# An LSTM decoder step with the low half of h formed by one scan instruction

### Which function is being tuned?

```python
def step(carry, xw):
    h, c = carry
    z = xw + h @ U
    i, f, g, o = jnp.split(z, 4, axis=-1)
    i = jax.nn.sigmoid(i)
    f = jax.nn.sigmoid(f)
    g = jnp.tanh(g)
    o = jax.nn.sigmoid(o)
    c = f * c + i * g
    h = o * jnp.tanh(c)
    return ((h, c), h)
...
    latent = jnp.concatenate([h_fwd, h_bwd], axis=-1)
    rep = jnp.broadcast_to(latent[:, None, :], (x.shape[0], x.shape[1], 2 * H))
    dec = _lstm(rep @ Wd + bd, Ud, return_sequences=True)
    return dec @ Wo + bo
...
h = h + _L0_attn_ref(_layernorm(h, axis=-1), ...)
h = h + _L0_ffn_ref(_layernorm(h, axis=-1), ...)
```

### Which lines change?

A scan runs along the free axis and computes state = state * a + or - b, element by element. Here a lies in PSUM (dec_mul) and b in SBUF (dec_sub), in triples for each of the 8 columns: a = (0, o, tanh c), b = (-s, -s, ha) with s = 0.5 * H_SCALE. The state goes through s, s * o + s (which is osc) and osc * tanh c - ha, which is hb; every third element of the scan's output is hb. ScalarE writes o and tanh c straight into dec_mul; ha is written into dec_sub and read from there by TensorE with a stride of three. osc and ha are still formed by instructions of their own. Full h is formed after the scan and ahead of the feed-forward piece. TensorE runs the high part of gate o after the low part of the other three. scaled_o stands ahead of cell. The feed-forward pieces sit at other steps u, the gelu's polynomial takes one VectorE instruction instead of two, and the pieces of the tail change their order.

```diff
@@ -178,6 +178,8 @@
         H = [sb(f"H{d}", [128, B]) for d in range(2)]
         ha = [sb(f"ha{d}", [128, B], F16) for d in range(2)]
         hb = [sb(f"hb{d}", [128, B], F16) for d in range(2)]
+        dec_sub = sb("dec_sub", [128, 3 * B], F16)
+        dec_out = sb("dec_out", [128, 3 * B], F16)
         zc = sb("zc", [128, 32])
         zcs = [sb(f"zcs{p}", [128, 32], F16) for p in range(2)]
         hist = sb("hist", [128, CC])
...
@@ -272,8 +273,15 @@
         HIGH_AT, LOW_AT = 85, 97
 
         tc = [p_x0[:, B * (1 + d):B * (2 + d)] for d in range(2)]
+        dec_mul = p_x[0][:, 2 * B:5 * B]
         z_bank = (zA, p_a)
         o_bank = (zB, p_small)
+
+        def third(ap, k):
+            return ap.rearrange("p (b k) -> p b k", k=3)[:, :, k]
+
+        dec_o, dec_tc = third(dec_mul, 1), third(dec_mul, 2)
+        dec_ha, dec_hb = third(dec_sub[:, :], 2), third(dec_out[:, :], 2)
 
         def own(i, rows=HALF):
             return wrow[0:rows, i * HALF * B:(i + 1) * HALF * B].rearrange("p (t b) -> p t b", b=B)
...
@@ -808,22 +816,24 @@
                     elif first and g == 3:
                         last.then_inc(L["zo"][d], 1)
 
-            def recur(d, net, t, par):
+            def recur(d, net, t, par, h_high=None, h_low=None):
 
                 def high(g):
                     for part in (Ua, Ul):
-                        mm(z(g, d, par), U(part, net, g), ha[d][:, :], start=False)
+                        mm(z(g, d, par), U(part, net, g), ha[d][:, :] if h_high is None else h_high, start=False)
 
                 def low(g):
-                    return mm(z(g, d, par), U(Ua, net, g), hb[d][:, :], start=False)
+                    return mm(z(g, d, par), U(Ua, net, g), hb[d][:, :] if h_low is None else h_low, start=False)
 
                 pe.wait_ge(L["ha"][d], t + 1)
-                for g in range(4):
+                for g in range(4 if h_high is None else 3):
                     high(g)
                 pe.wait_ge(L["hb"][d], t + 1)
                 for g in range(3):
                     last = low(g)
                 last.then_inc(L["zgfi"][d], 1)
+                if h_high is not None:
+                    high(3)
                 low(3).then_inc(L["zo"][d], 1)
 
             def enc_body(c, ahead, extra=None):
...
@@ -1087,15 +1101,17 @@
                         act.wait_ge(S["cen"], 2 + q)
                         act.activation(sqT[:, c * CC:c * CC + CC], p_t[0:D, 0:CC], ACT.Square).then_inc(S["sq"], 1)
 
-            def step(d, t, par, zp):
+            def step(d, t, par, zp, out=None):
                 act.wait_ge(L["zgfi"][d], t + 1)
                 act.activation(G[d][:, par, 1:4, :], z_bank[d][:, zp * 3 * B:(zp + 1) * 3 * B].rearrange("p (g b) -> p g b", g=3),
                                ACT.Tanh, scale=Z_ACT).then_inc(L["gates"][d], 1)
                 act.wait_ge(L["zo"][d], t + 1)
-                act.activation(G[d][:, par, 4, :], o_bank[d][:, zp * B:(zp + 1) * B], ACT.Tanh,
+                if out is not None:
+                    act.wait_ge(L["hfull"][d], t)
+                act.activation(G[d][:, par, 4, :] if out is None else dec_o, o_bank[d][:, zp * B:(zp + 1) * B], ACT.Tanh,
                                scale=Z_ACT).then_inc(L["ogate"][d], 1)
                 act.wait_ge(L["cell"][d], t + 1)
-                act.activation(tc[d], G[d][:, 1 - par, 0, :], ACT.Tanh, scale=0.5).then_inc(L["tanhc"][d], 1)
+                act.activation(tc[d] if out is None else out, G[d][:, 1 - par, 0, :], ACT.Tanh, scale=0.5).then_inc(L["tanhc"][d], 1)
 
             def enc_body(c, extra=None):
                 for u in range(CH_T):
...
@@ -1111,33 +1127,33 @@
 
             def mlp(u, k):
 
-                if u == 1:
+                if u == 2:
                     act.wait_ge(S["fcen"], k + 1)
                     act.activation(sq[:, :], p_small[0:D, 0:CC], ACT.Square).then_inc(S["fsq"], 1)
                     act.copy(cen[:, :], p_small[0:D, 0:CC]).then_inc(S["cenc"], 1)
-                elif u == 7:
+                elif u == 9:
                     act.wait_ge(S["u_mm"], 2 * k + 2)
-                    act.activation(usq[:, :], p_b[:, 0:256], ACT.Square).then_inc(S["usq"], 1)
-                elif u == 8:
-                    act.wait_ge(S["r_mm"], k + 1)
-                    act.copy(wrow[:, bass.ds(k * CC, CC)], p_a[:, 256:256 + CC]).then_inc(S["wrow"], 1)
-                elif u == 9:
+                    act.activation(usq[:, :], p_b[:, 0:256], ACT.Square, scale=GELU_C ** 0.5).then_inc(S["usq"], 1)
+                elif u == 11:
                     act.wait_ge(S["uin2"], k + 1)
                     act.activation(uth[:, :], uin2[:, :], ACT.Tanh, scale=GELU_S).then_inc(S["uth"], 1)
                 elif u == 12:
+                    act.wait_ge(S["r_mm"], k + 1)
+                    act.copy(wrow[:, bass.ds(k * CC, CC)], p_a[:, 256:256 + CC]).then_inc(S["wrow"], 1)
+                elif u == 15:
                     act.wait_ge(S["ab_mm"], k + 1)
                     act.copy(ab[:, bass.ds(k * 128, 128)], p_x1[:, CC:2 * CC]).then_inc(S["ab"], 1)
 
             def dec_body(k, behind):
                 for u in range(CH_T):
-                    step(0, k * CH_T + (T + u), u % 2, 0)
+                    step(0, k * CH_T + (T + u), u % 2, 0, dec_tc)
                     if behind:
                         mlp(u, k - 1)
 
             dec_body(0, False)
             with act.Fori(1, CHUNKS) as k:
                 dec_body(k, True)
-            for u in range(CH_T):
+            for u in (2, 9, 12, 11, 15):
                 mlp(u, CHUNKS - 1)
             store(act, 1)
             store(act, 3)
...
@@ -1486,10 +1502,10 @@
                 v.scalar_tensor_tensor(G[d][:, 1 - par, 0, :], prod[d][:, 0, :], 0.5, prod[d][:, 1, :], ALU.mult,
                                        ALU.add).then_inc(L["cell"][d], 1)
 
-            def scaled_o(d, t, par):
+            def scaled_o(d, t, par, o=None):
 
                 v.wait_ge(L["ogate"][d], t + 2)
-                v.tensor_scalar(osc[d][:, :], G[d][:, par, 4, :], 1.0, 0.5 * H_SCALE, ALU.add,
+                v.tensor_scalar(osc[d][:, :], G[d][:, par, 4, :] if o is None else o, 1.0, 0.5 * H_SCALE, ALU.add,
                                 ALU.mult).then_inc(L["osc"][d], 1)
 
             def state_high(d, t, h_out):
...
@@ -1503,6 +1519,18 @@
 
                 v.wait_ge(L["hfull"][d], t + 1)
                 v.tensor_tensor(hb[d][:, :], h_out, ha[d][:, :], ALU.subtract).then_inc(L["hb"][d], 1)
+
+            def decoder_state(t):
+
+                v.wait_ge(L["tanhc"][0], t + 1)
+                v.wait_ge(L["osc"][0], t + 1)
+                v.tensor_tensor(dec_ha, osc[0][:, :], dec_tc, ALU.mult).then_inc(L["ha"][0], 1)
+                v.wait_ge(L["ha"][0], t + 2)
+                v.tensor_tensor_scan(dec_out[:, :], dec_mul, dec_sub[:, :], 0.0, ALU.mult, ALU.subtract).then_inc(L["hb"][0], 1)
+
+            def decoder_full(h_out):
+
+                v.tensor_tensor(h_out, osc[0][:, :], dec_tc, ALU.mult).then_inc(L["hfull"][0], 1)
 
             def enc_body(c, ahead, extra=None):
 
...
@@ -1540,9 +1568,12 @@
                                    A("bd").rearrange("p (g o) -> p g o", o=1).broadcast_to([128, 4, B]), ALU.mult,
                                    ALU.add).then_inc(S["zc"], 1)
             v.memset(G[0][:, 0, 0, :], 0.0).then_inc(S["zc"], 1)
-            v.memset(ha[0][:, :], 0.0).then_inc(S["zc"], 1)
-            v.memset(hb[0][:, :], 0.0).then_inc(S["zc"], 1)
-            v.wait_ge(S["zc"], 4)
+            v.memset(dec_ha, 0.0).then_inc(S["zc"], 1)
+            v.memset(dec_out[:, :], 0.0).then_inc(S["zc"], 1)
+            v.memset(third(dec_sub[:, :], 0), -0.5 * H_SCALE).then_inc(S["zc"], 1)
+            v.memset(third(dec_sub[:, :], 1), -0.5 * H_SCALE).then_inc(S["zc"], 1)
+            v.memset(dec_mul, 0.0).then_inc(S["zc"], 1)
+            v.wait_ge(S["zc"], 7)
             v.tensor_copy(zcs[0][:, :], zc[:, :]).then_inc(S["zcs"], 1)
             v.wait_ge(S["zcs"], 1)
             v.tensor_tensor(zcs[1][:, :], zc[:, :], zcs[0][:, :], ALU.subtract).then_inc(S["zcs"], 1)
...
@@ -1566,24 +1597,20 @@
                     v.wait_ge(S["varp"], 2 * k + 2)
                     v.tensor_scalar(rstd[:, :].bitcast(I32), ru[:, :].bitcast(I32), -1.0, ROOT_MAGIC, ALU.mult,
                                     ALU.add).then_inc(S["vseed"], 1)
-                elif u == 5:
+                elif u == 6:
                     v.wait_ge(S["fbc"], k + 1)
                     v.wait_ge(S["cenc"], k + 1)
                     v.tensor_tensor(xn[0:D, :], p_a[0:D, CC:2 * CC], cen[:, :], ALU.mult).then_inc(S["xn"], 1)
-                elif u == 6:
+                elif u == 7:
                     v.wait_ge(S["xn"], k + 1)
                     v.tensor_tensor(parts[0:D, :], h2[:, :], xn[0:D, :], ALU.add).then_inc(S["at"], 1)
-                elif u == 7:
+                elif u == 10:
                     v.wait_ge(S["usq"], k + 1)
-
```

(73 more changed lines are left out.)

### What did one profiled run look like?

One profiled execution on the slowest core, in us unless ns is written; L12 is line 12 of the kernel. 1 busy time (PEld: TensorE's weight loads), 2 busy tenths in 40 slices (PEclk: granted clock), 3 DMA queues, 4 the chain that ended last, 5 costly groups with the idle time before them and its releaser, 6 DMA issues.

```text
span 715.1 us, 29065 instructions
## 1 busy us (share of the span) xinstructions
PE 549.4 (77%) x10362; PEld 456.4 (64%) x10362; DVE 512.3 (72%) x3832; ACT 310.3 (43%) x1942; POOL 79.6 (11%) x275
## 2 busy tenths in 40 slices
PE   6998999888888888888885576776776777677764
PEld 5766877777777777777764455565555555555553
DVE  5787898997777777777776565665665666566577
ACT  3676545555555555555553233333333333333330
POOL 7674011000000000000000011011011011001100
PEclk9997555555555555555555555555555555555555
DMA  8990000000000000000000000000000000000001
GB/s 333 386 401 14 3 4 2 4 3 4 4 0 0 0 0 0 0 0 0 0 3 3 1 2 0 0 0 0 0 0 0 0 0 0 0 0 0 1 1 23
DMA packets 5843, 21.33 MB, mean 30 GB/s; under 512 B 2641, under 2 KB 2771, under 8 KB 3734
## 3 DMA queue, kind: packets, MB, share of 16 engines
q1 hardware_dynamic: 4214, 19.79, 7.1%
q0 software_dynamic: 768, 0.53, 0.3%
q10 hardware_dynamic: 800, 0.20, 0.1%
HBM read 19.99 MB, written 0.39 MB: 29 GB/s over the span
## 4 chain that ended last, share of the span: by engine, by line
DVE 36%; PE 31%; ACT 17%; issue 9%; POOL 5%; DMA 1%; DVEq 0%; ACTq 0%; POOLq 0%
PE zA L510 16%; ACT p_x L1098 11%; DVE prod L1480 9%; DVE G L1486 8%; DVE ha L1499 8%; ACT G L1092 6%; DVE H L1500 5%; PE p_a L510 5%; DVE hb L1505 4%; PE zB L510 3%; PE p_b L510 2%; PE p_x L510 2%; POOL emb L399 2%; PE p_t L510 2%; PE p_small L510 1%
## 5 line engine op out<-in xcount | busy, mean ns | idle before, releaser
L1098 ACT ACTIVATE p_x<-G 128x8 f32<-128x8 f32 x576 | 103.8, 180 | 217.7 <-DVE G L1486 217.7
L510 PE MATMUL zA<-ha,Ua 128*128 128x8 f16 x1149 | 113.5, 175 | 70.2 <-DVE ha L1499 67.9
L1480 DVE SCALAR_TENSOR_TENSOR prod<-G 128x16 f32<-128x16 f32 x576 | 101.2, 176 | 79.6 <-ACT G L1092 77.4
L510 PEld LDWEIGHTS zA<-ha,Ua 128*128 128x128 f16 x1149 | 81.7, 105 | 112.4 <-DVE ha L1499 104.4
L1499 DVE TENSOR_TENSOR ha<-osc,p_x 128x8 f16<-128x8 f32 x576 | 93.8, 163 | 81.3 <-ACT p_x L1098 79.2
L1092 ACT ACTIVATE G<-zA 128x24 f32<-128x24 f32 x384 | 72.9, 190 | 127.7 <-PE zA L510 125.8
L510 PE MATMUL zA<-ha,Ul 128*128 128x8 f16 x1149 | 105.5, 168 | 0.0
L1486 DVE SCALAR_TENSOR_TENSOR G<-prod 128x8 f32<-128x8 f32 x576 | 96.0, 167 | 6.6
L1492 DVE TENSOR_SCALAR osc<-G 128x8 f32<-128x8 f32 x576 | 94.9, 165 | 0.0
L510 PE MATMUL zA<-hb,Ua 128*128 128x8 f16 x1149 | 92.2, 174 | 0.5 <-DVE hb L1505 0.2
L510 PEld LDWEIGHTS zA<-ha,Ul 128*128 128x128 f16 x1149 | 85.7, 108 | 0.0
(11 more groups left out here) (293 smaller groups left out, 1572.8 us busy)
## 6 DMA issues: line engine op xcount, KB each, us to landing
X<-xg SPq DMA_DIRECT2D x8, 1024.0 KB, 12.5
XT<-xt SPq DMA_DIRECT2D x8, 1024.0 KB, 16.0
ca<-packa SPq DMA_DIRECT2D x2, 512.0 KB, 15.4
ca<-packa SPq DMA_DIRECT2D x1, 768.0 KB
ca<-packa SPq DMA_DIRECT2D x1, 264.5 KB, 3.5
emb<-table,hidx POOLq DMA_INDIRECT x16, 6.2
ca<-packa SPq DMA_DIRECT2D x1, 221.5 KB, 15.7
out<-fin SPq DMA_DIRECT2D x2, 96.0 KB, 1.9
```

Source lines behind the costliest of these rows:

```text
L510: return pe.matmul(o, l, r, start=start, stop=stop, skip_group_check=True)
L1098: act.activation(tc[d], G[d][:, 1 - par, 0, :], ACT.Tanh, scale=0.5).then_inc(L["tanhc"][d], 1)
L1480: v.scalar_tensor_tensor(prod[d][:, :, :], G[d][:, par, 2:4, :], 1.0, G[d][:, par, 0:2, :], ALU.add, ALU.mult).then_inc(L["prod"][d], 1)
```

### How long did it take before?

| | before |
|---|---|
| median of 3 runs | 717.03 us (716.77 to 717.15) |
| the profiled execution | 716.94 us |
| its span | 715.1 us |
| PE (TensorE) busy | 549.4 us (77%) |
| DVE (VectorE) busy | 512.3 us (72%) |
| ACT (ScalarE) busy | 310.3 us (43%) |
| chain that ended last | DVE 36%, PE 31%, ACT 17%, issue 9% |

### What did the forecast say?

It took the decoder's one chain through TensorE, ScalarE and VectorE, period times 192 steps, as the bound. A gain of 0.03 to 0.06 us per step, 6 to 11 us in all, gave 709.5 us, range 704.5 to 716.5.

### What happened to the run time?

Change in run time: -0.49%.

The kernel takes 713.67 us (median of five runs, 713.28 to 716.05) against 717.15 us, a ratio of 0.9951 with a 95% interval of 0.994 to 0.9963: faster by 3.5 us, where 7.5 us were forecast. The time lies inside the forecast range, 4.2 us above the 709.5 us that were forecast.

What follows compares the result with a forecast made beforehand.

Steps and rivals of the forecast that it cites:

- which wait ends last: Decoder step, low matmuls: hb, landing at 505.42 us and followed 0.05 us later by the low part, releases them, not TensorE.
- only six stand ahead: TensorE in a decoder step: six high matmuls before the low part, the sixth starting at 505.35 us, so TensorE allows the gain.
- the price of the scan itself: VectorE, 24 elements: about 0.19 us at the products-to-cell slope, 0.20 to 0.22 us at twice or three times it.
- The size that was worked out with it: Whole kernel: a gain of about 8 us if the built-in scan runs at half throughput, as the skill says.
- the gain per step: Decoder step, from ha to the low part: 0.03 to 0.06 us less, times 192 steps 6 to 11 us.
- the same sum: Decoder step: ha's end at 505.14, 0.03 us wait, the scan, then the low part at 505.41 to 505.44 us.
- moved pieces at zero: Feed-forward pieces at other decoder steps, and the tail: put at no cost and no gain.
- 0.05 us of slack: VectorE in a decoder step: scaled o, now ahead of the cell, issued by 506.13, before the cell's 506.18 us.
- the rival: Decoder scan with a fixed price, 0.28 us: low part 0.03 us late, kernel 723 us; slower was given 0.16.

### Why was the prediction right in its direction and wrong in its size?

**The main cause.** The kernel is faster by 3.5 us because the scan lets hb land earlier, and the low matmuls, and with them the next gates, wait for hb in every one of 192 decoder steps: 1.593 us per plain step against 1.618. Three runs show it. With hb formed from full h again, all else of the change kept, the kernel took 720.1 us, and 718.22 with the columns side by side besides: the gain was gone (717.88 us for the kernel before). With a scan of twice the length the step grew by 0.05 us, as the scan did (207 to 257 ns). With the old order of TensorE put back alone the time stayed (713.7 us).

**Right: which wait ends last.** The prediction said that hb and not TensorE releases the low part. It does before and after; in a plain step the last high matmul is issued 0.03 us or more ahead of the low part, whether six or eight stand there. So eight would have left room too: that only six stand ahead, which the prediction counted on, was not needed.

**Right: the price of the scan itself.** It was put at 0.19 to 0.22 us by bounds; it is 207 ns. At 2.08 ns per element (207 ns for 24, 257 for 48) the scan takes 1.7 times the slope of about 1.2 ns that the products against the cell show (176 against 166 ns for eight elements more). The bounds were narrower than their reason: the steeper slope was laid on the last eight elements alone, and on all 24 twice and three times the slope would be about 0.22 and 0.25 us. That the scan fell inside them is in part luck. The Trainium skill, "DVE: opcode table, instruction layouts, handler registers and perf-mode slots", section 6, says that the built-in scan runs at half throughput. The traces are near that: 2.08 against about 1.2 ns per element. The size that was worked out with it, about 8 us, was still too large, for the reasons that follow.

**Wrong: the gain per step, the term that was mis-sized.** 0.03 to 0.06 us were forecast, 0.025 measured; with the scan at its 207 ns the same sum gives 0.043. The sum took ha at its old duration, a wait of 0.03 us behind it, and 0.05 us from hb to the low part. The scan starts 0.204 us after ha starts and not 0.19, since ha, written into every third place, takes 169 ns and not 163, and the wait is 0.034 us. The low part follows the scan's end by 0.058 us; it followed hb by 0.055 before, so here the change cost next to nothing, and the 0.05 was read low from rows of two decimals. That ha's length is the stride's work was shown in the form without a scan, where columns side by side brought ha from 170 back to 163 ns and hb from 173 to 167. With four hundredths of a microsecond at stake, 0.01 here and 0.01 there took nearly half of the forecast.

**Wrong: moved pieces at zero.** They cost 1.2 us net, by the lengths of the steps. About 0.7 us goes at the chunk ends. There scaled o, now ahead of the cell, comes 0.1 us late in one step and takes the cell along, and that step is 0.07 us longer. The prediction gave this place 0.05 us of slack from a plain step, and there it held; it did not hold in the one step of a chunk that follows VectorE's piece on the second feed-forward sum. With that piece and the matmuls that feed it moved one step earlier, the late step moved with them; why it is late stays open. Another 0.46 us is one step of the last chunk, in which the mean's matmul was put beside the ranking's eight transpositions; with these moved one step on, the pair was at 1.59 and 1.65 us.

**Not borne out: the rival.** A scan dear enough to end later than the old way, at 0.28 us, would have given 723 us. At 24 elements it is not; at 48 elements it took 257 ns and the kernel 723.28 us, slower than before. The prediction's sum with 257 ns would have made that kernel only about 1.3 us slower than before; it is the same 0.02 us per step too low here, and the moved pieces come on top.

### What carries over to other kernels?

When a change shortens one link of a chain that runs hundreds of times, price the handovers beside it too: a stride of three on the small operands cost 1.9 us in the form without the scan (720.1 against 718.22 us). With the scan in place its price was not measured apart; 7 ns on ha in 191 steps would be 1.3 us, an estimate. In this kernel TensorE runs its filler work ahead of the matmuls that take the state, and VectorE runs its own after forming that state. So a piece that TensorE takes from VectorE must stand two steps behind its source; one step behind, the matmuls on the state wait until the source and the piece are through (0.9 and 1.2 us longer steps in the two kernels that had it so). An instruction moved ahead of one on the chain needs its slack in the worst step, not in the plain one.

### What did the runs show of the hardware that was not expected?

By the two lengths that were run, the scan has no start price beyond a plain instruction's: 2.08 ns per element above about 157 ns (207 less 24 of them), where an 8-element multiply takes 163 ns in all. In the step after VectorE's piece that writes the upper 64 partitions from PSUM with three operands (0.36 us), the second instruction starts 0.20 us after the first and not 0.10, in all seven kernels that have scaled o ahead of the cell; other pieces of VectorE, some of them longer (0.41 us), do not do this, and the same step of the first chunk, which has no pieces, is not late. Before the change the second instruction was the cell, which starts 0.21 us after the products in every step, so the same delay could not have been seen there; whether it was there no run shows.
